# Token splits and weight splits ahead of the turned activations in the steps before a half tile, and the bias wait on ScalarE

## What was changed

In steps whose next tile is a half tile (`s.at(1).half`), and only there, ScalarE and VectorE do the token split of tile s+2 (`high_x`, `low_x`) after the second quarter, where it stood behind the fourth, and so ahead of the two activations of the turned tile. In blocks 0 and 2 (`lead` is 1) the four splits of the second weights stand in the first two quarters of such a step, two in each; in block 3 they stay as they were. In block 2 the wait for the bias b1 is taken out of TensorE's token transposes and put ahead of ScalarE's first activation that uses it. No instruction that computes is added or removed.

```diff
--- before.py
+++ after.py
@@ -1215,8 +1215,6 @@
                          for u in range(lead + 1)]
             h_part = [[h_parts[:, (2 * u + q) * 2048:(2 * u + q + 1) * 2048].rearrange("p (c s) -> p c s", c=FC)
                        for q in range(2)] for u in range(2)]
-            x_part = [[xT_parts[:, (2 * u + q) * 512:(2 * u + q + 1) * 512].rearrange("p (c s) -> p c s", c=DC)
-                       for q in range(2)] for u in range(2)]
 
             def h_half(u, z):
                 at = (2 * u + z) * 2048
@@ -1227,7 +1225,13 @@
                 return xT_parts[:, at:at + DC * s.width * P].rearrange("p (c s) -> p c s", c=DC)
 
             swiglu = kind == "swiglu"
-            quarters2 = ((0,), (1,), (2,), (3,)) if lead else ((0, 1, 2, 3), (), (), ())
+            def quarters2(next_is_half):
+                if not lead:
+                    return (0, 1, 2, 3), (), (), ()
+                return ((0, 1), (2, 3), (), ()) if next_is_half else ((0,), (1,), (2,), (3,))
+
+            def x_after(next_is_half):
+                return 1 if next_is_half else 3
 
             def quarters(next_is_half):
                 return ((0, 1), (2, 3), (), ()) if next_is_half else ((0,), (1,), (2, 3), ())
@@ -1381,8 +1385,6 @@
 
                 def transposes(s):
                     t_eng.wait_ge(*s_xin[s.u](16 * (s.moved + s.width)))
-                    if b1 is not None:
-                        t_eng.wait_ge(*s_b1[s.u](16 * (s.it + 1)))
                     t_eng.wait_ge(*s_xsplit(s.t))
                     for n in range(s.width):
                         for c in range(DC):
@@ -1531,6 +1533,8 @@
                     if kind == "gelu":
                         a.activation(h_raw[:, p % 2, :], of, ACT.Gelu_apprx_tanh).then_inc(s_act.sem, 1)
                         return
+                    if p == 0:
+                        a.wait_ge(*s_b1[s.u](16 * (s.it + 1)))
                     per_chunk = P if s.half else SLOTS
                     chunks = 512 // per_chunk
                     for n in range(chunks):
@@ -1582,7 +1586,7 @@
 
                 def step(s):
                     for q in range(4):
-                        for q2 in quarters2[q]:
+                        for q2 in quarters2(s.at(1).half)[q]:
                             if s.at(lead).exists():
                                 high2(s.at(lead), q2)
                         if s.at(1).exists():
@@ -1593,8 +1597,8 @@
                                     high(m, s.at(2), q1)
                         if q == 0 and not s.first():
                             evict(s.at(-1))
-                    if s.at(2).exists():
-                        high_x(s.at(2))
+                        if q == x_after(s.at(1).half) and s.at(2).exists():
+                            high_x(s.at(2))
 
                 steps(a, step)
                 evict(Step(0, NT - 1))
@@ -1704,8 +1708,8 @@
                                     low(m, s.at(2), q1)
                         if q == 0 and not s.first():
                             evict_with_bias(s.at(-1))
-                    if s.at(2).exists():
-                        low_x(s.at(2))
+                        if q == x_after(s.at(1).half) and s.at(2).exists():
+                            low_x(s.at(2))
                     if searching(s):
                         cap_search["raise_limits"](v, ch, s.t - 2)
                     if L == 3 and s.now and s.k == NT - 1:
```

## The program it belongs to

```python
x = x + _L0_ffn_ref(_layernorm(x, axis=-1), L0_ffn_gate_w, L0_ffn_w1, L0_ffn_w2)
...
x = x + _L2_ffn_ref(_layernorm(x, axis=-1), L2_ffn_gate_w, L2_ffn_gate_b, L2_ffn_W1, L2_ffn_b1, L2_ffn_W2, L2_ffn_b2)
...
x = x + _L3_ffn_ref(_layernorm(x, axis=-1), L3_ffn_router_gate, L3_ffn_gate_w, L3_ffn_up_w, L3_ffn_down_w)

# block 0: weighted sum over the chosen experts of  gelu(x @ w1[e]) @ w2[e]
# block 2: the same with                            relu(x @ W1[e] + b1[e]) @ W2[e] + b2[e]
# block 3: the same with                            (silu(x @ gate_w[e]) * (x @ up_w[e])) @ down_w[e]
# x has 2048 tokens of 256, the hidden width is 1024
```

## Baseline

| what | value |
|---|---|
| time, median of 3 | 2094.14 us (2088.26 to 2095.89) |
| profiled execution: its own time, its span | 2089.14 us, 2087.4 us |
| PE busy | 1607.3 us, 77% |
| DVE busy | 1441.6 us, 69% |
| ACT busy | 878.7 us, 42% |
| POOL busy | 522.1 us, 25% |
| granted TensorE clock, mean | 0.871 |
| chain that ended last | PE 48%, DVE 24%, issue 13%, POOL 5%, DMA 4%, ACT 4% |

### One profiled run, no edit

How to read it: one execution, slowest core, us unless ns; L and a number is a source line. 1 busy time by engine, 2 the same in 40 slices (tenths; PEclk the granted TensorE clock), 3 DMA queues, 4 the chain that set the end, 5 groups by cost and what they waited for, 6 DMA issues and landing times.

```text
span 2087.4 us, 33114 instructions
## 1 busy us (share of the span) xinstructions
PE 1607.3 (77%) x10588; PEld 1486.3 (71%) x10588; DVE 1441.6 (69%) x2914; ACT 878.7 (42%) x1701; POOL 522.1 (25%) x596
## 2 busy tenths in 40 slices
PE   3886498988488788886755878885697289999993
PEld 3775488887477677774555878885586279998993
DVE  4875767775787466666357667674886569898984
ACT  2441366564234222212204555652242156766761
POOL 2421134343143000000001353441432103323221
PEclk8996699999699689997757999997798589999997
DMA  2001466664300200000015655653000256766654
GB/s 71 1 1 41 139 217 208 222 203 135 101 0 1 76 21 0 0 0 0 1 41 166 206 191 195 205 192 100 30 1 1 88 182 233 243 217 214 230 200 144
DMA packets 152995, 235.67 MB, mean 113 GB/s; under 512 B 18280, under 2 KB 120828, under 8 KB 152892
## 3 DMA queue, kind: packets, MB, share of 16 engines
q1 hardware_dynamic: 141660, 203.74, 29.7%
q0 software_dynamic: 11232, 30.69, 4.6%
HBM read 210.66 MB, written 23.72 MB: 112 GB/s over the span
## 4 chain that ended last, share of the span: by engine, by line
PE 48%; DVE 24%; issue 13%; POOL 5%; DMA 4%; ACT 4%; SPq 1%; DVEq 1%; POOLq 0%; ACTq 0%
PE psum L1378 9%; PE psum L1380 9%; PE psum L1379 8%; PE psum L1818 3%; DVE h_parts L1639 3%; DVE w_parts L1607 3%; PE psum L1819 3%; PE psum L1820 3%; PE psum L901 3%; POOL probs L486 2%; DVE h_parts L1634 2%; DVE x L1746 2%; PE psum L562 1%; PE psum L2028 1%; DMA arena<-xn_scratch,ids_now 1%
## 5 line engine op out<-in xcount | busy, mean ns | idle before, releaser
L1378 PE MATMUL psum<-xT_parts,w_parts 128*128 128x256 f32 x1024 | 311.1, 304 | 90.3 <-DVE xT_parts L1621 66.1
L1379 PE MATMUL psum<-xT_parts,w_parts 128*128 128x256 f32 x1024 | 305.9, 299 | 0.0
L1380 PE MATMUL psum<-xT_parts,w_parts 128*128 128x256 f32 x1024 | 305.2, 298 | 0.0
L1378 PEld LDWEIGHTS psum<-xT_parts,w_parts 128*128 128x128 f32 x1024 | 213.1, 208 | 99.5 <-issue 79.5
L1378 PE MATMUL psum<-w_parts,h_parts 128*128 128x256 f32 x936 | 272.3, 291 | 3.3 <-DVE w_parts L1615 3.3
L1607 DVE TENSOR_TENSOR w_parts<-arena,w_parts 128x512 fp32r<-128x512 f32 x368 | 236.8, 685 | 41.4 <-ACT w_parts L1490 41.3
L1380 PE MATMUL psum<-w_parts,h_parts 128*128 128x256 f32 x936 | 265.2, 283 | 0.0
L1379 PE MATMUL psum<-w_parts,h_parts 128*128 128x256 f32 x936 | 265.2, 283 | 0.0
L1490 ACT CAST w_parts<-arena 128x512 fp32r<-128x512 f32 x368 | 210.2, 624 | 112.0 <-DMA arena<-in_L_ffn_gate_w 39.2
L1501 ACT CAST w_parts<-arena 128x512 fp32r<-128x512 f32 x276 | 165.8, 625 | 134.4 <-PE psum L1380 105.5
L1379 PEld LDWEIGHTS psum<-xT_parts,w_parts 128*128 128x128 f32 x1024 | 213.8, 209 | 0.0
(11 more groups left out here) (343 smaller groups left out, 3551.4 us busy)
## 6 DMA issues: line engine op xcount, KB each, us to landing
arena<-in_L_ffn_w SPq DMA_DIRECT2D x92, 512.0 KB, 4.4
arena<-in_L_ffn_W SPq DMA_DIRECT2D x92, 512.0 KB, 4.2
arena<-in_L_ffn_gate_w SPq DMA_DIRECT2D x46, 512.0 KB, 3.7
arena<-in_L_ffn_up_w SPq DMA_DIRECT2D x46, 512.0 KB, 5.4
arena<-in_L_ffn_down_w SPq DMA_DIRECT2D x46, 512.0 KB, 5.3
y_back<-ys_scratch SPq DMA_DIRECT2D x48, 256.0 KB, 4.1
xn_scratch<-arena SPq DMA_DIRECT2D x3, 2048.0 KB, 7.6
arena<-in_L_ffn_b SPq DMA_DIRECT2D x23, 128.0 KB
```

The lines of the kernel that those rows point to most:

```text
L1378: t_eng.matmul(o, ah, bh, start=first, stop=False)
L1379: t_eng.matmul(o, ah, bl, start=False, stop=False)
L1380: return t_eng.matmul(o, al, bh, start=False, stop=last)
```

## Measured

Faster: a run takes 1.5% less time than it did.

The changed kernel took 2060.43 us (median of 4, 2059.23 to 2061.78) against 2093.22 us for the kernel before, run beside it: a ratio of 0.9846, 95% interval 0.9826 to 0.9866, that is 32.8 us less. The prediction was 2065 us within 2045 to 2086, and faster. The profiled execution took 2059.23 us, 29.9 us less than that of the kernel before (2089.14 us).

A forecast was written before the change was run, and what follows sets the result against it. TensorE was taken to stand still for VectorE's token split: 31 us from those waits plus 6 us from the bias, less about 8 us lost, gives 2094 - 29 = 2065 us, between 2045 and 2086.

The forecast's parts named there:

- The mechanism named: At one half tile, VectorE's token split stood behind the turned tile's last low part, costing TensorE about 1.1 us.
- The price: TensorE's waits for the token split before a half tile: 1.5 us each, between 1.1 and 1.9, 31 us in all.
- the count: TensorE's first hidden-layer starts in steps whose next tile is a half tile: 21 waits, 7 in each of three mixtures.
- The bias term: Bias wait before TensorE's token transposes: 6 waits, 12.2 us; half counted as gain, 6 us, since other transfers bind nearby.
- The loss of 8 us: About 8 of the 37 us gain taken as lost to other waits and to activations that come later.
- The way to a slower kernel: ScalarE waits for late second weights before copying the half tile out: 1.7 us in 14 steps, about 2118 us.

## Looking back

### Why the prediction was right, and by which errors it came out

**The main cause.** TensorE waited for VectorE's token split (the high and low parts of the next tokens) in each step whose next tile is a half tile, in blocks 0 and 2, because the split stood in VectorE's list behind the activations of the turned tile, with two splits of the second weights among them. There were 14 such waits, 8.7 us in block 0 (7 of 1.2 to 1.35) and 13.0 in block 2 (7 of 1.8 to 1.9), and after the change there were none. The new order without the move of the bias wait took the kernel from 2094.3 to 2075.7 us (ratio 0.9899, 0.9849 to 0.9948); the move of the bias wait without the order took it to 2091.3 us (0.9973, 0.9952 to 0.9994). So the larger part of the 32.8 us comes from the order: by the medians 18.6 us by itself, and about 31 us where the bias wait is moved already. The two alone add up to 21.6 us; the other 11 us came only with both. Between the order alone and the full change block 2's stalls before the token transposes fell from 16.5 to 4.7 us, while GpSimd copies of over 6 us, behind which gathers come late, went from six to none; the runs do not separate the two.

**The mechanism named was right.** The prediction read, at one half tile of block 0, a token split that ended 1.1 us after TensorE had finished, and said that it could have been done earlier. The changed kernel's split ends 2.3 us before TensorE needs it. It said also that the gain is kept, because the next step's list on VectorE starts with a wait that hangs on the earlier hidden layer; block 0 became 9.1 us shorter for 8.7 us of waits removed, so it was kept there.

**The price was right and the count was wrong.** The prediction took 21 waits, 7 in each of three mixtures, at 1.5 us: 31 us. The 14 waits that there were averaged 1.55 us, though the mean of 1.9 us that was its upper bound came from the longer waits of other steps (2.5 us each in block 0). Block 3 had none. Its turned tile needs only a split after the turn, so the token split was done 0.5 us before TensorE wanted it, and block 3 stayed at 287 us. The number of steps of a kind was taken for the number of waits. Of the 35 waits that the profile puts down to the token split, 12 lie in such steps, and two more stand there without a releaser; listing them by their times would have shown that none is in block 3. The term measured 21.7 us.

**The bias term had the right sign; its size is not settled.** The wait for the bias ahead of the token transposes was put at 6 us, half of the 12.2 us of idle time named for it. Moved alone it cut block 2's stalls before the transposes from 13.7 to 8.3 us, and in that profiled execution block 2 got no shorter, since the waits for the token split rose by 5.0 us and the matmul time by 2.0 us. The time fell by between 1 and 10 us. On top of the new order the same move took the kernel from 2075.7 to 2060.4 us.

**The loss of 8 us was of the right kind and somewhat too large.** The prediction took 8 us off for other waits that would grow. Block 2's waits in steps of full tiles rose by 5.7 us, from 19.1 to 24.8.

**Two terms were not in the prediction.** The same 1,723 matmuls of block 2 took 6.7 us less in the changed kernel (237.3 to 230.5). The mean granted clock of the stretch is 0.93 in both and hides the difference: before the change twelve spells of 3.3 to 3.8 us in which the clock was at 1.2 instead of 2.4 GHz stood behind TensorE's stalls for the token split, after it seven of 3.1 to 6.1 us. In the hidden layers 203 of 658 matmuls of 128 x 256 started 0.21 us apart instead of 0.12 before, 139 after; 64 x 0.09 us is about 6 of the 6.7 us. And the stalls before the transposes fell by 9.0 us, to 4.7, of which the bias wait alone gave 5.4; in the changed kernel's profile no GpSimd copy of row numbers lasted over 6 us, against four before. Block 2 adds up: 13.0 and 9.0 less, 5.7 more, 6.7 less, is 23.0 against a measured 22.9 us. The forecast of 29 us against 32.8 measured is thus a right reason with sizes off, and its closeness is in part luck: some 10 us too much for the waits of block 3 that did not exist were made up by the shorter matmuls, the shorter stalls before the transposes and the smaller loss.

**The way to a slower kernel did not come.** The prediction named one: that ScalarE, asking for all second weights before it copies the half tile out, would stop the turn in the middle of TensorE's output. No such stall of 0.1 us or more stands in blocks 0 and 2 of the changed kernel's TensorE timeline.

**Either half of the order does most of it.** With the bias wait moved and only the token split early the kernel took 2056.5 us, the full change's time within the intervals. With the bias wait moved and only the weight splits early it took 2069.9 us, and 0.24 to 0.40 us a wait stayed in block 0, 0.78 to 0.98 in block 2. With the bias wait moved alone it took 2091.3 us.

**Still open.** With the bias wait moved and only the token split early, five GpSimd copies lasted over 6 us and block 2 was 5.8 us longer than under the full change: its stalls before the transposes were longer (15.1 against 4.7), its other waits shorter. Its median time was not longer, and the execution that was profiled was the slowest of its four (2064.5 us). So the count of such copies differs from execution to execution or from order to order, and a single profile does not say which. Giving the copies to ScalarE did not keep GpSimd free: nine issues of the scatter lasted 6.3 to 6.5 us instead, and the changed kernel took 2082.5 us.

### What to carry to other kernels

When an engine works through a list in order, look at what the next engine waits for last and move it ahead of anything in the list that waits for a third engine, if its own inputs are there long before. Price such a move wait by wait, from the waits with their times, and not by the number of steps of that shape: of 21 steps here, 7 had no wait at all. A sum of idle times is not yet a forecast: what the bias wait gave up came back whole behind the next waits in the profile in which it was moved alone, and fewer stalls also shortened the matmuls behind them in block 2.

### What the runs showed of the hardware

In block 2 a GpSimd copy of 128 or 256 integers, the row numbers for the scatter, takes 0.2 to 0.8 us. It took 6.22 to 6.25 us in 25 cases over five kernels, each time when it started as VectorE ran a cast and then a row of operations from SBUF to SBUF without a gap. In all 25 it ended 0.12 to 0.14 us after VectorE's next operation that reads PSUM had started (1365.48 against 1365.36 with both orders and no bias move). Copies that started 0.22 to 0.27 us after the start of a cast were never held up so long; of those that started 0.29 to 0.35 us after it some were, and others passed sooner (in 0.73 us at 1201.74 in the kernel before). What decides is finer than these rows show. The Trainium skill, "SBUF — State Buffer", section "Who interferes with whom", says that VectorE and GpSimd share a port pair, that casts and operations with two SBUF inputs can contend for it, and that the one that comes second "fully blocks" until the first instruction is done. The 6.25 us agree with full blocking; they differ in the length, since the copies waited through 10 to 12 VectorE instructions and not one. The same page of the Trainium skill, section "SBUF: two separate sides", says that a VectorE operation in a two-port mode, as a float32 copy from SBUF to SBUF, also keeps GpSimd from writing the descriptors of its DMAs. With the copies given to ScalarE, 18 issues of the scatter took 6.33 to 6.51 us, where it is 1 us otherwise, which agrees in kind. Here too they lasted through a whole row of VectorE instructions, most of them subtractions with two SBUF inputs and not copies: all 18 ended 0.94 to 0.97 us after the start of VectorE's next operation that reads PSUM.

In block 2 a removed stall was worth more than its own time, through TensorE's granted clock. Spells at 1.2 instead of 2.4 GHz stood there behind the stalls for the token split. These are one before the change, behind the stall of 1.90 us that ended at 1154.38, and one after it, behind the stall of 3.45 us that ended at 1156.28 (the third number from the end is the granted clock):

```profile
1155.09:1158.48 3.39, 3.39 (x18) 3.39 (x17) 0.71 (x2) 1.58 (x4) 0.00 (x0) 0.50 0.82 289
```

```profile
1156.28:1161.57 5.29, 5.29 (x25) 5.29 (x25) 1.29 (x3) 1.86 (x4) 0.00 (x0) 0.50 0.71 207
```

With half the stalls for the token split gone there were seven such spells instead of twelve, and the matmuls took 6.7 us less. In block 0 as many stalls went and nothing came of it: 223.3 us of matmuls before, 223.0 after. There the clock can also differ behind equal stalls. Two periods of the changed kernel that follow each other, each behind the same stall of 2.54 us, were:

```profile
387.24:421.94 34.70, 32.16 (x247) 31.41 (x247) 26.47 (x47) 21.47 (x42) 14.54 (x16) 0.96 0.68 220
421.94:455.38 33.44, 30.90 (x246) 30.14 (x247) 26.48 (x47) 21.48 (x42) 14.56 (x16) 0.99 0.70 226
```

The one with a mean granted clock of 0.96, that is with more of its time at 1.2 GHz, took 1.26 us longer, all of it matmul time.
